# The second FFN's last chunk in two pairs of tiles, in a fused attention and FFN kernel

## The diff under test

For the second FFN (f = 1), the second chunk is taken as two pairs of tiles, 4 and 5, and 6 and 7. The first pair's norm, transposes, gate, logits, softmax, rT and ins become entries of `tail`, and the last query tile's string has seven more X for them. Tile 6 has its stats and its norm right behind its own projection. Behind the last projection come tile 7's norm, the output products of tile 4, the last pair's transposes, gate, logits and softmax, the output products of tile 5, the last pair's rT and ins, and the output products of tiles 6 and 7. The first pair's transposed input lies in an area of its own (`xnT_pair`), and in these pairs the low part follows each ins unit at once. The counters of semaphores follow the new order. The computed values are the same.

```diff
-    "SEEXEXXEEVSEEEVVEEXXEEVEEVXVEEESVVEEESEEVEEVEEVVEEESVEEEVVVSSS",
+    "SEEXEXXEEVSEEEVVEEXXEEVEEVXVEEXESVXVEEXESXEEVEXEVEXEVVEEXESVEEEVVVSSS",
...
+    def norm_tiles(b, l, t0, t1):
+        step("norm", b, l, t0, t1)
+
     def norm(b, l, c, stats=TPC):
 
         for t in range(TPC * (c + 1) - stats, TPC * (c + 1)):
             step("stats", b, l, t)
-        step("norm", b, l, c)
+        norm_tiles(b, l, TPC * c, TPC * (c + 1))
 
     def turn(b, l, c):
...
                 lambda: unit("dve", "logits", b, 1, 0),
                 lambda: step("soft", b, 1, 0), lambda: step("stats", b, 3, TPC),
                 lambda: unit("act", "rT", b, 1, 0),
-                lambda: unit("dve", "ins", b, 1, 0, 0), lambda: unit("dve", "ins", b, 1, 0, 1),
+                lambda: unit("dve", "ins", b, 1, 0), lambda: unit("dve", "ins", b, 1, 2),
                 lambda: outs(b, 1, 0), lambda: outs(b, 1, 1),
-                lambda: step("stats", b, 3, TPC + 1), lambda: outs(b, 1, 2), lambda: outs(b, 1, 3)]
+                lambda: step("stats", b, 3, TPC + 1), lambda: outs(b, 1, 2), lambda: outs(b, 1, 3),
+                lambda: norm_tiles(b, 3, TPC, TPC + 2), lambda: unit("act", "turn", b, 3, TPC),
+                lambda: unit("act", "gate", b, 1, TPC), lambda: unit("dve", "logits", b, 1, TPC),
+                lambda: step("soft", b, 1, TPC), lambda: unit("act", "rT", b, 1, TPC)]
         if b + 1 < B:
             tail.append(lambda: norm(b + 1, 0, 0))
+        tail.append(lambda: unit("dve", "ins", b, 1, TPC))
         for e in ahead:
             if e[0] == "behind":
                 if tail:
                     tail.pop(0)()
                 continue
             softmax(e)
+            if e == ("unit", "wo", NT - 2):
+                step("stats", b, 3, NT - 2)
+                norm_tiles(b, 3, NT - 2, NT - 1)
             if b + 1 < B and e == ("unit", "ot", NT - 1, 1):
                 assert not tail
                 unit("act", "turn", b + 1, 0, 0)
@@ -249,30 +259,38 @@
                 step("va", b + 1, 0)
 
         assert not tail
-        norm(b, 3, 1, TPC - 2)
+        step("stats", b, 3, NT - 1)
+        norm_tiles(b, 3, NT - 1, NT)
+        outs(b, 1, TPC)
         if b + 1 < B:
             sigs(b + 1, 0)
-        turn(b, 3, 1)
+        unit("act", "turn", b, 3, TPC + 2)
         if b + 1 < B:
             unit("act", "sig", b + 1, 1, 0)
-        unit("act", "gate", b, 1, 1)
+        unit("act", "gate", b, 1, TPC + 2)
         if b + 1 < B:
             step("weigh", b + 1, 0)
-        unit("dve", "logits", b, 1, 1)
-        step("soft", b, 1, 1)
+        unit("dve", "logits", b, 1, TPC + 2)
+        step("soft", b, 1, TPC + 2)
+        outs(b, 1, TPC + 1)
         if b + 1 < B:
             unit("act", "sig", b + 1, 1, 2)
+        unit("act", "rT", b, 1, TPC + 2)
+        if b + 1 < B:
             unit("act", "sig", b + 1, 2, 0)
-        unit("act", "rT", b, 1, 1)
+        unit("dve", "ins", b, 1, TPC + 2)
         if b + 1 < B:
             unit("act", "sig", b + 1, 2, 2)
-        unit("dve", "ins", b, 1, 1, 0)
-        unit("dve", "ins", b, 1, 1, 1)
-        outs(b, 1, *range(TPC, NT))
+        outs(b, 1, TPC + 2, TPC + 3)
         if b + 1 < B:
             step("weigh", b + 1, 1)
             sigs(b + 1, 3)
     return units, events
+
+
+def group_end(f, t0):
+
+    return t0 + (2 if f == 1 and t0 >= TPC else TPC)
...
+        xnT_pair = area(2 * NQS_WORDS, KT, CH)
...
-        def norm_T(l, c):
-
+        def norm_T(l, t):
+
+            if (l, t // 2) == (3, TPC // 2):
+                return xnT_pair
+            c = t // TPC
             return xnT_early if (l, c) == (1, 0) else xnT[:, :, c * CH:(c + 1) * CH]
 
...
-                    _, f, c = args
+                    _, f, t0 = args
+                    t1 = group_end(f, t0)
+                    c, at = divmod(t0 * P, CH)
+                    w = (t1 - t0) * P
                     eng.wait_ge(fold_ready, 1)
-                    eng.wait_ge(*turned(b, 2 * f + 1, TPC * c + TPC - 1))
+                    eng.wait_ge(*turned(b, 2 * f + 1, t1 - 1))
                     for kt in range(KT):
-                        mm = eng.matmul(bank[kt * QR:(kt + 1) * QR, 0, :], gateT[:, kt, :],
-                                        norm_T(2 * f + 1, c)[:, kt, :], start=True, stop=True,
+                        mm = eng.matmul(bank[kt * QR:(kt + 1) * QR, 0, 0:w], gateT[:, kt, :],
+                                        norm_T(2 * f + 1, t0)[:, kt, at:at + w], start=True, stop=True,
                                         tile_position=(0, kt * QR))
...
                 elif kind == "ins":
-                    _, f, c, th = args
-                    if f == 1 and c == 0 and th == 0:
+                    _, f, t = args
+                    c, at = divmod(t * P, CH)
+                    if f == 1 and t == 0:
 
                         for a in range(NT // 2):
                             eng.wait_ge(*moved(b, a))
-                    mine = slice(th * CH // 2, (th + 1) * CH // 2)
+                    mine = slice(at, at + CH // 2)
                     eng.tensor_tensor(hf[c][:, :, mine], bank[:, :, :].rearrange("p a (b q) -> p (a b) q", b=2),
-                                      norm_T(2 * f + 1, c)[:, :, mine], ALU.mult).then_inc(dve_took, 1)
-                    if th == 1:
-
-                        for th in range(2):
-                            mine = slice(th * CH // 2, (th + 1) * CH // 2)
-                            eng.wait_ge(hi_ready, 2 * ffn_index(b, f, c) + th + 1)
-                            eng.tensor_tensor(h_lo[:, :, mine], hf[c][:, :, mine], h_hi[:, :, mine].bitcast(F32),
-                                              ALU.subtract).then_inc(lo_ready, 1)
+                                      norm_T(2 * f + 1, t)[:, :, mine], ALU.mult).then_inc(dve_took, 1)
+
+                    if f == 1 and t >= TPC:
+                        lows = (t,)
+                    else:
+                        lows = (t - 2, t) if t % TPC == 2 else ()
+                    for low in lows:
+                        mine = slice(low % TPC * P, low % TPC * P + CH // 2)
+                        eng.wait_ge(hi_ready, half_index(b, f, low) + 1)
+                        eng.tensor_tensor(h_lo[:, :, mine], hf[c][:, :, mine], h_hi[:, :, mine].bitcast(F32),
+                                          ALU.subtract).then_inc(lo_ready, 1)
```

More of the change, by code:

```diff
@@ L173, in plan @@
         attn_a(b, HA + 2, HA + 3, route, lambda: unit("act", "rT", b, 0, 0),
-               lambda: unit("dve", "ins", b, 0, 0, 0), lambda: unit("dve", "ins", b, 0, 0, 1))
+               lambda: unit("dve", "ins", b, 0, 0), lambda: unit("dve", "ins", b, 0, 2))
         if b == 0:
@@ L186, in plan @@
         turn(b, 1, 1)
-        unit("act", "gate", b, 0, 1)
+        unit("act", "gate", b, 0, TPC)
         unit("dve", "q", b, 0, 1)
-        unit("dve", "logits", b, 0, 1)
-        step("soft", b, 0, 1)
+        unit("dve", "logits", b, 0, TPC)
+        step("soft", b, 0, TPC)
         unit("dve", "q", b, 0, 2)
-        unit("act", "rT", b, 0, 1)
-        unit("dve", "ins", b, 0, 1, 0)
-        unit("dve", "ins", b, 0, 1, 1)
+        unit("act", "rT", b, 0, TPC)
+        unit("dve", "ins", b, 0, TPC)
+        unit("dve", "ins", b, 0, TPC + 2)
         unit("dve", "q", b, 0, 3)
@@ L531, in turned, with half_index @@
             return took_at(unit_of["turn", b, l, t - t % 2])
-        def norm_T(l, c):
+        def norm_T(l, t):
+            if (l, t // 2) == (3, TPC // 2):
+                return xnT_pair
+            c = t // TPC
             return xnT_early if (l, c) == (1, 0) else xnT[:, :, c * CH:(c + 1) * CH]
-        norm_order = {e[1:]: n for n, e in enumerate(e for e in events if e[0] == "norm")}
+        norm_order = {e[1:4]: n for n, e in enumerate(e for e in events if e[0] == "norm")}
+        norm_tiles = [(b, l, t) for b, l, t0, t1 in (e[1:] for e in events if e[0] == "norm") for t in range(t0, t1)]
+        tile_order = {tile: n for n, tile in enumerate(norm_tiles)}
         stats_order = {e[1:]: n for n, e in enumerate(e for e in events if e[0] == "stats")}
         def normed(b, l, t):
-            return norm_order[b, l, t // TPC] * TPC + t % TPC + 1
-        def ffn_index(b, f, c):
-            return (2 * b + f) * NC + c
+            return tile_order[b, l, t] + 1
+        soft_order = {e[1:]: n for n, e in enumerate(e for e in events if e[0] == "soft")}
+        def half_index(b, f, t):
+            return ((2 * b + f) * NT + t) // 2
         def tile_index(b, f, t):
@@ L684, in pad_weights, with after_norm @@
                 eng.tensor_copy(wk[:, :, 0, R_VALUE:HP], wqkv[:, :, HB * DH + DH:]).then_inc(pads_ready, 1)
-            def after_norm(b, l, c):
-                n = norm_order[b, l, c]
-                mine = slice(TPC * c, TPC * (c + 1))
+            def after_norm(b, l, t0, t1):
+                n = norm_order[b, l, t0]
+                mine = slice(t0, t1)
```

(97 more changed lines are left out.)

## What the kernel has to compute

```python
x = x + attn_a(layernorm(x), bv_q, bv_k, bv_v)
x = x + ffn(layernorm(x), ...)
x = x + attn_b(layernorm(x), Wqkv, Wo)
x = x + ffn(layernorm(x), ...)

def ffn(x, weight, bias, gate_w, in_channel_scale, out_channel_scale):
    xf = x.reshape(-1, H)
    routing = softmax(xf @ gate_w.T, axis=1)          # E = 8
    in_scale = routing @ in_channel_scale
    out_scale = routing @ out_channel_scale
    out = xf * in_scale @ sign(weight).T * out_scale + bias
```

## The kernel as it stood

| what | value |
|---|---|
| median of 3 runs (lowest to highest) | 921.46 us (920.73 to 923.65) |
| the profiled execution's own time | 922.63 us |
| its span in the trace | 920.9 us |
| TensorE busy | 844.1 us, 92% |
| VectorE / ScalarE / GpSimd busy | 600.2 / 456.6 / 116.8 us |
| chain of work that ended last, by engine | PE 69%, DVE 17%, issue 7%, ACT 3%, POOL 2% |
| mean granted TensorE clock | 0.981 of full speed |

### Its profile

The page is one execution under the profiler, slowest core; times in us unless marked ns, Lnnn a source line. Parts: engine busy times, 40 slices in busy tenths (PEclk is TensorE's granted clock), DMA queues, the critical chain, the costliest instruction groups (busy, mean ns, idle before and its releaser), DMA issues.

```text
span 920.9 us, 13609 instructions
## 1 busy us (share of the span) xinstructions
PE 844.1 (92%) x5535; PEld 451.9 (49%) x5535; DVE 600.2 (65%) x886; ACT 456.6 (50%) x564; POOL 116.8 (13%) x166
## 2 busy tenths in 40 slices
PE   4999998899999999999888898888999999999956
PEld 3766845444434444444565685544434444445334
DVE  5443545599999887941364334748989988885124
ACT  2535242155566577577423523314467466757822
POOL 5431121010000002002405102001000000200020
PEclk9999999999999999999999999999999999999987
DMA  8000129460060000030030003882304200000001
GB/s 282 2 1 1 19 36 112 42 68 5 3 70 3 1 2 1 2 93 1 1 92 1 1 1 46 86 76 36 38 3 46 25 3 2 1 2 25 23 1 46
DMA packets 27592, 29.93 MB, mean 33 GB/s; under 512 B 2165, under 2 KB 21633, under 8 KB 27466
## 3 DMA queue, kind: packets, MB, share of 16 engines
q1 hardware_dynamic: 27488, 29.04, 21.0%
q10 hardware_dynamic: 42, 0.02, 0.0%
HBM read 8.61 MB, written 4.19 MB: 14 GB/s over the span
## 4 chain that ended last, share of the span: by engine, by line
PE 69%; DVE 17%; issue 7%; ACT 3%; POOL 2%; DMA 1%; DVEq 0%; POOLq 0%
PE aux L907 14%; PE pair L1059 9%; PE pair L1026 7%; PE aux L1085 6%; PE pair L954 6%; DVE mx L1312 6%; PE pair L992 6%; PE aux L893 5%; DVE nmx L1312 4%; PE pair L1001 3%; PE pair L945 3%; DVE st L1216 2%; PE aux L1075 2%; DVE xn L1179 1%; POOL x L697 1%
## 5 line engine op out<-in xcount | busy, mean ns | idle before, releaser
L857 ACT ACTIVATE pb<-pair 128x1024 f32<-128x1024 f32 x288 | 284.1, 1026 | 148.3 <-PE pair L1059 110.3
L1312 DVE TENSOR_REDUCE mx<-pair 128x2 f32<-128x1024 f32 (+3 forms) x216 | 245.7, 1180 | 23.1 <-PE pair L1026 15.8
L907 PE MATMUL aux<-pb,vb 128*32 128x512 f32 x1152 | 151.0, 603 | 0.0
L1026 PE MATMUL pair<-kst_all,qs 64*128 64x512 f32 (+3 forms) x768 | 138.0, 400 | 8.1 <-DVE nmx L1312 4.5
L1059 PE MATMUL pair<-qs,kst_all 64*128 64x512 f32 x576 | 128.4, 465 | 3.2 <-DVE mx L1312 1.6
L1026 PEld LDWEIGHTS pair<-kst_all,qs 64*128 64x128 f32 x768 | 66.4, 185 | 76.5 <-DVE mx L1312 23.8
L1059 PEld LDWEIGHTS pair<-qs,kst_all 64*128 64x128 f32 x576 | 51.8, 184 | 84.9 <-DVE mx L1312 29.8
L1312 DVE TENSOR_REDUCE nmx<-pair 128x2 f32<-128x768 f32 (+3 forms) x88 | 92.8, 1118 | 0.2
L691 POOL TENSOR_TENSOR rstd<-ve,neghalf 128x4 f32<-128x4 f32 x16 | 16.4, 1028 | 563.7 <-DVE ve L1166 563.7
L954 PE MATMUL pair<-work,xnT 128*128 128x512 f32 (+1 forms) x192 | 72.5, 520 | 5.1 <-DVE work L1225 4.8
L992 PE MATMUL pair<-wT,h_split 128*128 128x512 f32 x256 | 70.6, 420 | 2.8 <-ACT h_split L820 2.8
(11 more groups left out here) (150 smaller groups left out, 881.8 us busy)
## 6 DMA issues: line engine op xcount, KB each, us to landing
qs<-qT_hi SPq DMA_DIRECT2D x32, 256.0 KB, 9.9
x<-in_L_attn_a_x_dram SPq DMA_DIRECT2D x8, 512.0 KB, 4.2
qs<-narrow SPq DMA_DIRECT2D x24, 128.0 KB, 5.4
qs<-q_early SPq DMA_DIRECT2D x8, 256.0 KB, 12.7
qs<-h_split SPq DMA_DIRECT2D x8, 256.0 KB, 9.4
out_dram<-xn SPq DMA_DIRECT2D x4, 512.0 KB, 3.6
out_dram<-work SPq DMA_DIRECT2D x4, 512.0 KB, 3.9
signs<-in_L_ffn_weight_dram SPq DMA_DIRECT2D x1, 1024.0 KB, 7.2
```

Of the source, the lines that this page charges most:

```text
L857: eng.activation(pb[:, n % NPB, :, :], bank[:, :, :], ACT.Exp).then_inc(act_took, 1)
L907: mm = eng.matmul(aux[0][j * QR:(j + 1) * QR, :], vb[:, kt, :], pb[:, exp_index[u["k"]] % NPB, i, :], start=(kt == 0), stop=(kt == qt), ti ...
L1026: mm = eng.matmul(bank[:, i, a * w:(a + 1) * w], qs[mine, qt // 2 % NQS, g + a, qt % 2 * P:(qt % 2 + 1) * P], kst[qt // 2][mine, c * CH:c ...
L1312: eng.tensor_reduce(o, bank[:, :, 0:n * w].rearrange("p j (a w) -> p j a w", a=n), AX.X, ALU.max, negate=True).then_inc(dve_took, 1)
```

## Measured

Run time stayed within half a per cent, up by 0.39%.

The kernel became slower: 925.23 us against 921.50 us (medians of 22 runs each), ratio 1.0039 with a 95% interval of 1.0026 to 1.0053. The profiled execution has a span of 924.0 us, 3.1 us more than before.

The account below looks back on a forecast made before the run. Behind the second sequence's last projection it took one chain of dependences, not an engine's throughput, as the bound. The sum 11.5 + 7 - 8 = 10.5 us less gave 911 us, 905 to 917.5 in 8 cases of 10.

Parts of the forecast that it names:

- The gain: Shortened chains behind both sequences' last projections: 11.5 us at the second sequence's end plus 7 us behind the first.
- 11.5 us at the second sequence's end: Behind the second sequence's last projection: halved small steps, and tile 4's and 5's products filling TensorE's waits, save about 11.5 us.
- 7 behind the first sequence: Same stretch behind the first sequence, 35.0 us up to the next tiles' load; other work already fills waits, so 7 us.
- The cost: First pair's steps in the busy block: 3 us of TensorE per sequence plus 1 us for buffers held, 8 us in all.
- The prediction's way to slower: Seven steps each hold up TensorE 1.5 us or more in both sequences: over 21 us, near 925 us; slower 0.05.

## Afterwards

### Why the prediction was wrong

**The main cause.** The prediction forecast 10.5 us less, and the kernel took 3.7 us more. The change puts the first pair's expert softmax, on VectorE, behind tile 6's addition, stats and norm, and TensorE, which takes its list in order, stood idle for 3.2 us in each sequence at the transpose of the routing, for that softmax. Of these, stats and norm account for 2.4 us, and GpSimd's addition of the bias behind the norm, which held up one step of the softmax, for 0.95. With one entry of the order moved two places ahead, so that the softmax stands ahead of tile 6's projection, the wait is gone, and the kernel took 911.87 us against 920.38 for the kernel before (ratio 0.9918), where the change as made took 925.23 against 921.50 (ratio 1.0039). The stretch from tile 6's addition to tile 7's fell by 3.2 us in the first sequence and 7.6 in the second. Two more orders bear it out: with only tile 6's stats and norm moved behind the softmax, which still stood behind the addition, the wait was gone too and the time 911.43 us against 920.38, and with the transpose asked for three exponentials later it was 916.52 against 920.71.

**The gain was sized nearly right.** The prediction had 11.5 us at the second sequence's end and 7 behind the first sequence, 18.5 in all. The trace after shows 9.0 (36.9 to 27.9 us from the last addition to the end) and 7.7 (39.25 to 31.57 us, from the last addition to the next sequence's stats that wait for the load), 16.7 in all. Most of what is missing at the end lies at tile 5's output products. They stand ahead of the last pair's routing transpose in TensorE's list, and at the reduced clock they took 3.78 us. Timeline of the kernel after, where the routing is ready at 905.22 us and its transpose starts 2.4 us later:

```profile
905.04 0.18 DVE L1236 TENSOR_TENSOR rstk<-rt,rt_hi 128x32 f32<-128x32 f32 x1
907.65 0.63 PE L1010 MATMUL pair<-ident,rstk 128*64 128x128 f32 x2
```

In the execution with tile 6's norm behind the softmax the same products took 2.11 us at 2.4 GHz, this gap was 0.5 us, and the end gained 11.0 us, close to the forecast.

**The cost was the step that failed.** The prediction took 8 us for the first pair's steps in the softmax's last block: 3 us of TensorE's work and 1 for buffers in each of the two sequences. In the trace they cost 21.4 us: 2.9 in the first sequence and 2.8 in the second up to tile 6's addition, and from there to tile 7's addition 6.35 and 9.3. The first two are the work itself, TensorE's transposes, gate and logits of the pair (1.09, 0.61 and 0.61 us) with a wait of 0.43 us. The others hold the wait of 3.2 us, the clock behind it (1.2 GHz for some 3 us; eight products with the values took 1.93 us instead of 1.07), the transpose of the routing and the input scales, and, in the second sequence, 3.0 us in the last projection. With the softmax ahead of the projection the cost is 10.6 us, 2.6 above the forecast, so the term was roughly right for a list in which TensorE finds its operands ready. What the prediction left out was to follow VectorE's list from the logits to the softmax: it priced the pair's work and the buffers, and not the wait between an answer and the one who asks for it.

**The prediction's way to slower had the direction, and half of the mechanism.** It was that each of the seven steps would hold up TensorE by 1.5 us or more, which costs over 21 us and ends near 925 us. The time came out there and the cost was 21.4 us, but that agreement is luck: one step of the seven held TensorE up by 3.2 us, waits for buffers stayed at 0.4 to 0.6 us each, and the rest was the pair's work and the clock. The block had room: with the better order TensorE took in the same units for about 10.6 us, and the chain gave 18.2 back.

**What stays open.** In the second sequence the last projection took 3.67 us before and 6.68 after, at a granted clock of 0.54 from 889 to 896 us. The first line is from the kernel before, the second from the kernel after:

```profile
880.29 3.67 PE L1085 MATMUL aux<-wo,xnT 128*128 128x512 f32 x8 [0.78 <-ACT xnT L845]
889.42 6.68 PE L1121 MATMUL aux<-wo,xnT 128*128 128x512 f32 x8 [0.78 <-ACT xnT L878]
```

In all five executions TensorE stood idle three times just ahead of it, for 0.79, 0.90 and 0.78 us. The projection took 3.67 us again with the softmax ahead of tile 6's projection, but 5.37 with tile 6's norm behind the softmax and 5.06 with the transpose later, where the wait at the transpose was absent or 0.3 us. So 3.0 of the 21.4 us go with the clock of one stretch, and the runs do not show that the wait lowers it there. Nothing was tried that changes the clock alone. These 3.0 us are about as much as the whole span grew (3.1 us), so the wait is shown to take away much of the gain, and it is not shown that without the slow projection the kernel would still be slower than before. Part of the lead of the other orders may go with the clock as well: its mean over an execution was 0.974 to 0.987 in the 22 runs of the change as made and 0.983 to 0.992 in the 19 runs of the three other orders. That the order as made costs more than the clock of that projection is shown by the first sequence, where the last projection took 3.67 us in both orders and the block still differed by 3.2 us.

### What to carry to other kernels

When a chain of small steps is put into a busy stage, walk each engine's list from one step of the chain to the next: whatever stands between two steps of the chain on the producer's engine can become the latency that the in-order consumer pays. Here it was one tile's stats and norm and what GpSimd did beside them; the addition that itself waited for TensorE cost nothing when it alone stood ahead of the softmax. Moving the waiting instruction later helps only as far as nothing else stands behind it in that engine's list; bringing the answer forward removed the wait. Here one letter, moved two places in an order string, turned a loss of 3.7 us into a gain of 8.5 us.

### What the runs showed of the hardware

A small VectorE product of two operands (`rt`, 128x16) took 1.12 us instead of 0.17, and ended at 870.96 us, just as GpSimd's addition of the bias (869.67 to 870.93 us) ended; it did so in both sequences (and with the transpose later, 1.15 us), and nowhere where no such addition ran beside it: the other 44 of the five traces took 0.17 to 0.19 us. A larger addition of two operands on VectorE (128x512, 0.69 us by itself) took 1.27 to 1.30 us in all eight places of the four changed kernels where it began beside GpSimd's addition. The Trainium skill, "SBUF — State Buffer", section "SBUF: two separate sides", states that VectorE and GpSimd share one pair of ports as an exclusive lock, also for VectorE operations with two inputs in SBUF when the GpSimd operation reads SBUF, and that the later one is held up for the whole of the other's instruction. The trace agrees, with 0.95 us more for an operation of 0.17 us.
